# Recommender forward pass: sums of the third and fourth block of retrieved rows made by VectorE from batches instead of by adding transfers

### Which function is being tuned?

```python
mask = (sequence_ids != 0)[..., None]
gathered = item_embeddings[jnp.clip(sequence_ids - 1, 0)]
seq_emb = jnp.where(mask, gathered, 0.0)
denom = jnp.maximum(mask.sum(axis=1), 1)
pooled = seq_emb.sum(axis=1) / denom
user_rep = pooled @ W_rec.T + b_rec
retrieved = item_embeddings[retrieved_indices].mean(axis=1)
concat = jnp.concatenate([user_rep, retrieved], axis=1)
gate = jax.nn.sigmoid(concat @ gate_W.T + gate_b)
fused = gate * user_rep + (1.0 - gate) * retrieved
logits = fused @ proj_W.T + proj_b          # 2048 x 12500
```

### Which lines change?

Only blocks 0 and 1 still use adding transfers. Blocks 2 and 3 are gathered in batches as the others are, which makes 50 batches and 48 sums more. The lanes' slots, four groups, are handed to the batches once both lanes have been stored. The sums of the passes are 46, 48 and 74 (they were 26, 26 and 74), which leaves 168 sums for the logits (162 before), at 7 in 10 steps instead of 2 in 3. The three reloads in GpSimd's order come at index 102, 159 and 261 of the batches, instead of 61, 110 and 212.

```diff
-SUMMED = 4
+SUMMED = 2
...
-ADDS_PASS = (0, 26, 52, 126)
+ADDS_PASS = (0, 46, 94, 168)
...
         free = deque((group, None) for group in range(LANES * lane, GROUPS))
-        free += [(group, ("lane", 1)) for group in range(lane, LANES * lane)]
+        free += [(group, ("lane", group // lane)) for group in range(LANES * lane)]
         free.append((GROUPS, ("low",)))
...
-                if done == ADDS_PASS[2] + 4:
-                    free += [(group, ("lane", SUMMED - 1)) for group in range(lane)]
                 if done == ADDS_PASS[3]:
                     free += [(GROUPS + 1 + a, ("cvt",)) for a in range(3)]
...
-            turns = 1 if block < LANES else block - LANES + 2
+            turns = 1
             return 16 * turns * len(range(a, K, LANE))
...
-            return min(len(pl.adds), ADDS_PASS[NG - 1] + max(0, n - 3) * 2 // 3)
+            return min(len(pl.adds), ADDS_PASS[NG - 1] + max(0, n - 3) * 7 // 10)
...
                 if index == 3:
                     store_lane(0)
                     store_lane(1)
-                for turn in range(turns):
-                    if index == 3 + 2 * turn:
-                        if turn == 0:
-                            wait_ret_stored(pool, 0)
-                        gather_lane(2, turn)
-                    if index == 34 + 3 * turn // 2:
-                        if turn == 0:
-                            wait_ret_stored(pool, 2)
-                        gather_lane(3, turn)
-                if index == 33:
-                    store_lane(2)
-                if index == 59:
-                    store_lane(3)
-                if index == 61:
+                if index == 102:
                     load_ret(0)
-                if index == 110:
+                if index == 159:
                     load_ret(1)
-                if index == 212:
+                if index == 261:
                     load_ret(2)
...
-                    if g >= 2 and i == 1:
-                        finish_lane(g)
```

More of the change, by code:

```diff
@@ L473, in store_lane @@
                 pool.wait_ge(lane_made, block + 1)
-                pool.dma_start(ret_dram[:, block], gathered[:, block % LANES * LANE if block < LANES else 0])\
+                pool.dma_start(ret_dram[:, block], gathered[:, block * LANE])\
                     .then_inc(lane_stored[block], 16)
             def gather_lane(block, turn):
-                lane = block if block < LANES else 0
+                lane = block
                 for n in range(turn * LANE, min(turn * LANE + LANE, K)):
@@ L613, in finish_lane @@
             def finish_lane(block):
-                at = (block if block < LANES else 0) * LANE
+                at = block * LANE
                 for a in range(LANE):
```

### Where does the old version spend its time?

The page is one execution under the profiler, slowest core; times in us unless marked ns, Lnnn a source line. Parts: engine busy times, 40 slices in busy tenths (PEclk is TensorE's granted clock), DMA queues, the critical chain, the costliest instruction groups (busy, mean ns, idle before and its releaser), DMA issues.

```text
span 2204.4 us, 31419 instructions
## 1 busy us (share of the span) xinstructions
PE 2113.1 (96%) x12548; PEld 1084.0 (49%) x12548; DVE 1556.0 (71%) x1751; ACT 763.9 (35%) x972; POOL 1119.2 (51%) x830
## 2 busy tenths in 40 slices
PE   5678999999999999999999999999999999999999
PEld 4554555555555554444444444444444444444444
DVE  8998998878787875363677775568578863655554
ACT  5866776445444542233211121121111221212111
POOL 5683553688568876776566665446466600000000
PEclk9669999999999999999999999999999999999999
DMA  8998997999789989887689897659699973766665
GB/s 306 335 239 256 306 333 261 268 252 255 228 236 246 247 250 385 262 326 276 226 293 324 290 317 236 238 204 325 229 316 343 374 237 104 239 227 228 233 219 177
DMA packets 221999, 586.77 MB, mean 266 GB/s; under 512 B 21792, under 2 KB 120992, under 8 KB 218528
## 3 DMA queue, kind: packets, MB, share of 16 engines
q0 software_dynamic: 77632, 218.16, 35.4%
q1 hardware_dynamic: 91424, 264.21, 34.7%
q10 hardware_dynamic: 52800, 102.41, 12.3%
HBM read 448.21 MB, written 136.48 MB: 265 GB/s over the span
## 4 chain that ended last, share of the span: by engine, by line
PE 80%; DVE 7%; POOL 7%; ACT 3%; issue 2%; DVEq 1%; DMA 1%; ACTq 0%
PE pooled_ps L1057 36%; PE pooled_ps L983 22%; PE count_ps L1057 9%; PE count_ps L965 6%; PE count_ps L1011 5%; POOL gathered L487 4%; POOL gathered L465 2%; PE count_ps L1001 2%; DVE row_hots L586 2%; ACT counts L808 2%; DVE keys L588 2%; ACT counts L802 0%; DVE gathered L628 0%; DVE counts L639 0%; DVE counts L637 0%
## 5 line engine op out<-in xcount | busy, mean ns | idle before, releaser
L983 PE MATMUL pooled_ps<-mid,ring 128*128 128x512 f16 x3136 | 730.1, 381 | 6.5 <-ACT mid L826 4.8
L465 POOL DMA_INDIRECT gathered<-emb,ret_rows x466 | 576.5, 1237 | 284.3 <-DVE gathered L628 132.4
L983 PEld LDWEIGHTS pooled_ps<-mid,ring 128*128 128x128 f16 x3136 | 293.5, 98 | 320.5 <-issue 17.0
L778 DVE SCALAR_TENSOR_TENSOR ring<-pooled_ps,out_scale,counts 128x500 f32<-128x500 f32 x320 | 234.6, 736 | 277.0 <-PE pooled_ps L1057 272.4
L1057 PE MATMUL pooled_ps<-counts,keys 128*128 128x500 f16 x1920 | 418.3, 375 | 0.9 <-DVE mid L611 0.9
L1057 PE MATMUL pooled_ps<-counts,mid 128*128 128x500 f16 x1920 | 412.8, 374 | 2.2 <-DVE counts L668 2.2
L487 POOL DMA_INDIRECT gathered<-emb,ret_rows x184 | 344.6, 1873 | 136.3 <-ACT ring L816 63.0
L586 DVE TENSOR_TENSOR row_hots<-pair_columns,keys 128x2048 f16<-128x2048 f16 x256 | 312.8, 1222 | 85.0 <-PE count_ps L965 83.9
L965 PE MATMUL count_ps<-keys,row_hots 128*128 128x98 f16 x4096 | 278.4, 223 | 62.1 <-DVE keys L588 47.1
L965 PEld LDWEIGHTS count_ps<-keys,row_hots 128*128 128x128 f16 x4096 | 248.8, 106 | 140.8 <-DVE keys L588 61.8
L884 ACT ACTIVATE counts<-counts,strip_scale 128x2000 f16<-128x2000 f32 x75 | 147.0, 1960 | 483.7 <-PE pooled_ps L1057 288.5
(11 more groups left out here) (101 smaller groups left out, 1058.8 us busy)
## 6 DMA issues: line engine op xcount, KB each, us to landing
logits<-ring ACTq DMA_DIRECT2D x100, 1000.0 KB, 6.3
ring<-emb_parts SPq DMA_DIRECT2D x147, 512.0 KB, 5.6
counts<-proj_t SPq DMA_DIRECT2D x75, 1000.0 KB, 5.7
counts<-emb SPq DMA_DIRECT2D x14, 1792.0 KB, 10.5
emb_parts<-ring SPq DMA_DIRECT2D x49, 512.0 KB, 6.7
mid<-emb SPq DMA_DIRECT2D x46, 512.0 KB, 8.1
counts<-proj_b SPq DMA_DIRECT2D x75, 250.0 KB, 3.9
gathered<-emb,ret_rows POOLq DMA_INDIRECT x666, 5.9
```

The source lines that it names most:

```text
L465: pool.indirect_dma_start(slots[group][:, a], None, source, column(block, r * SLOT + a))\
L778: dve.scalar_tensor_tensor(rows[:, r % ROW_SLOTS, v], logit_ps[n % BANKS][:, 0:W], out_scale[:, t % 2, j // GROUP_BLOCKS:j // GROUP_BLOCKS ...
L983: last = pe.matmul(pooled_ps[:, m], ring_v[:, p % RING, c, part, m * P:(m + 1) * P], cvt[:, p % CVT, c], start=(i == 0 and c == 0 and part ...
```

### What were the times without the change?

| | |
|---|---|
| time, median of 3 | 2205.3 us (2203.98 to 2207.1) |
| the profiled execution | time 2206.17 us, span 2204.4 us |
| TensorE (PE) busy | 2113.1 us, 96% |
| VectorE (DVE) busy | 1556.0 us, 71% |
| ScalarE (ACT) busy | 763.9 us, 35% |
| GpSimd (POOL) busy | 1119.2 us, 51% |
| VectorE busy from 500 to 850 us | 275.83 of 350 us |
| TensorE's waits from 250 to 1200 us | 6.0 us for one-hot tiles, 4.8 us for widened counts, 0.9 us else |
| mean granted clock | 0.977 |
| plain gathers | 466 into `gathered`, mean 1237 ns of GpSimd, and 98 into `counts`, 1149 ns |
| adding gathers | 184, mean 1873 ns of GpSimd |
| VectorE's sums of batches | 1225 ns each |

### What happened to the run time?

The edit cost 1.3% of the run time.

The changed kernel takes 2233.37 us (median of 6, 2232.69 to 2235.35) against 2205.15 us before (median of 6, 2202.16 to 2207.43). The ratio is 1.0130, 95% interval 1.0117 to 1.0143: 28.2 us slower. The profiled execution took 2231.7 us, with a span of 2230.0 us against 2204.4.

A forecast was written before the change was run, and what follows sets the result against it. The prediction took TensorE, busy 96% of the span, to bound the kernel almost everywhere. It summed 2205.3 + 11 + 8 - 1 = 2223.3, so 2223 us, with a range of 2211 to 2232 us.

The forecast's parts named there:

- direction: Whole kernel: slower by over 0.2%, given a chance of 0.85.
- main step: GpSimd's order, last pass and logits: second and third reload issue behind later-freed gathers; TensorE waits some 11 and 8 us.
- 19 us for the two waits: TensorE's transposes after pair 33 of the last pass and step 112 of the logits: waits of 11 and 8 us.
- 8.7 us from issue to landing: Second reload, last pass: issued at 1002.9 or near 1005, landing near 1012 to 1014.
- The forecast issue of the second, 1002.9: Second reload, last pass: one sum (1.2) and two gathers (2.5) later; near 1005 if GpSimd lags.
- The step that failed: Second and third passes: 48 VectorE sums of 1.23 us replace 92 adding transfers under TensorE, -3 to +3 us.
- The way to the other side: Reloads and VectorE: fewer queue bytes, waits under 3 us together, 8 us given back, 2200 us; faster by over 0.2%: 0.07.

### Why was the prediction wrong?

**Its direction and its main step were right.** It said that the change puts the second and third reload of stored sums behind gathers that wait for later sums (the second behind sum 146, due in pair 33 of the last pass, the third behind the sum of step 109 of the logits), so that TensorE's transposes wait for them. They do, 8.4 us after pair 33 of the last pass and 6.3 us after step 112 of the logits. Fetching blocks that were stored earlier, and so taking the lateness away, brought the time from 2233.4 to 2214.9 us. Making only these two reloads late in the kernel before cost 19 us (2223.9 against 2204.8). The lateness is the main cause, with 18.4 of the 28.2 us.

**That its 19 us for the two waits met 18.4 is luck, from two terms that were off.** Waits of 11 and 8 us were forecast, with 8.7 us from issue to landing; the waits were 8.4 and 6.3, together 14.7. From the start of the issue to the first transpose 7.2 and 8.2 us passed (1011.95 to 1019.12, 1405.31 to 1413.48), and the third reload was issued some 1 us earlier against TensorE's progress than forecast. (The forecast issue of the second, 1002.9, is 1002.6 by its own terms, 998.94 + 1.2 + 2.5.) What the prediction left out made up for it: late in each wait the granted clock fell to half, 1.2 GHz, and stayed there for 6.8 us, 2.7 us (first) and 4.3 us (second) of it behind the wait. The mean clock from 1014 to 1034 us, and the same stretch with the reload early:

```profile
1014.00:1034.00 20.00, 14.88 (x73) 7.94 (x74) 4.90 (x4) 7.71 (x10) 12.46 (x13) 0.83 0.81 268
```

```profile
1014.00:1034.00 20.00, 20.00 (x86) 9.88 (x84) 8.59 (x14) 7.05 (x9) 15.47 (x15) 1.00 0.90 310
```

With the drop the two stretches cost 9.9 and 8.5 us. The Trainium skill, "TensorE: Matmul & The Clock Gate", Part 1, says that the gate sets the clock by how busy the engine has lately been; by that rule a wait can cost more than its own length, and the trace agrees (4.51 us for 16 matmuls behind the first wait, 3.62 elsewhere).

**The step that failed is the price of the 48 sums more.** They were put at -3 to +3 us, and at -1 in the sum, since VectorE was busy only 79% from 500 to 850 us and TensorE waited 11.7 us in all from 250 to 1200. With the reloads early the kernel still was 10 us slower than before (2214.9 against 2204.8). The average hid a local limit, which makes about half of this. In pair 8 of a pass VectorE makes a reciprocal, and with two slots for one-hot tiles it can't work far enough ahead to cover it. The kernel before, around it in the second pass:

```profile
414.51 1.23 DVE L586 TENSOR_TENSOR row_hots<-pair_columns,keys 128x2048 f16<-128x2048 f16 x1 [0.34 <-PE count_ps L965]
...
416.71 1.23 DVE L628 TENSOR_TENSOR gathered<-gathered 128x1024 f32<-128x1024 f32 x1
...
418.80 3.35 DVE L601 RECIPROCAL recip<-recip 128x512 f32<-128x512 f32 x1
...
425.00 0.55 PE L965 MATMUL count_ps<-keys,row_hots 128*128 128x98 f16 x8 [2.11 <-DVE keys L588]
```

and the changed kernel:

```profile
413.27 1.23 DVE L571 TENSOR_TENSOR row_hots<-pair_columns,keys 128x2048 f16<-128x2048 f16 x1 [0.38 <-PE count_ps L948]
...
415.47 1.22 DVE L613 TENSOR_TENSOR gathered<-gathered 128x1024 f32<-128x1024 f32 x1
...
418.81 1.23 DVE L613 TENSOR_TENSOR gathered<-gathered,mid 128x1024 f32<-128x1024 f32 x1
...
420.90 3.35 DVE L586 RECIPROCAL recip<-recip 128x512 f32<-128x512 f32 x1
...
427.10 0.55 PE L948 MATMUL count_ps<-keys,row_hots 128*128 128x98 f16 x8 [2.96 <-DVE keys L573]
```

Before, sums came in pairs 5 and 7, and VectorE still waited for TensorE (0.34 us, at 414.51) between them. Now pair 6 has one as well (415.47), there is no such wait after 413.27, and the reciprocal starts 2.1 us later than before, 0.9 more than the 1.2 us that TensorE was already behind. TensorE's wait grows from 2.1 to 3.0 us. The clock falls behind it, which it did not behind the 2.1, and each of the two passes loses 2.5 us: 0.9 by the longer wait, the rest by 3.4 us at half clock.

Leaving out the sums of pairs 7 and 8 and making them up in pairs 18 and 28 removed both the longer wait (1.65 us) and the drop, and took the time from 0.46% over the kernel before to 0.16%. Against TensorE's progress before, a pass now loses 1.0 us in place of 2.5, as the moved sums cost something where they went; the other 2.6 of the 5.6 us between the profiles of these two kernels lie in drops of the clock elsewhere. Making them up in pairs 9 and 10 instead removed nothing (0.51%), as it put a wait of 2.0 us and a drop where VectorE was still behind.

The way to the other side that the prediction named, queues with fewer bytes and 8 us given back by VectorE's waits for rows, did not come: the software queue moved the same 218.16 MB. The idle time of VectorE ahead of its sums that a gather ended did fall, from 50.5 to 32.4 us, but TensorE waited for no gather in either trace, so nothing came back.

**What is left open.** The last 0.16% is not taken apart. Of the 8.4 us by which the profile with the early reloads is behind, 5.0 come at the two reciprocals. The trace shows new waits of 0.9 and 0.7 us at the start of the third pass, where two sums and the closing of a block come together; they were not tried by themselves. In the changed kernel's profile the clock also fell behind a wait of 2.49 us in the last pass that the kernel before has too, without a drop, 1.6 us that no part of the change explains. Nor can the 1.2 us of the first pass be put down to the change: the kernel before with its reloads late is the same program up to there, and its profile is 2.7 us ahead behind the first pass and 3.6 us at 950 us.

### What carries over to other kernels?

When work is renumbered, count for each load not when its data is ready but behind which other item its issue now stands in the engine's order: here a batch's wait for a sum that came four pairs or four steps later cost 18 us of 28. Set spare time of a helping engine against the places where it is already late (its longest waits), not against its mean busy share: with a sum in each pair ahead of a 3.4 us reciprocal TensorE lost 2.5 us there, and with two of the sums made up ten and twenty pairs later 1.0 us. Made up at once they gained nothing: a catch-up has to wait until the engine is ahead again.

### What did the runs show of the hardware?

Whether a short wait of TensorE costs its own length or some 1.7 us more (half of 3.4 us at half clock) hung on little. Behind waits of 2.1 and 1.65 us at the reciprocal the granted clock stayed at 2.4 GHz in the profiled executions. Behind waits of 2.0 us (the sums of pairs 7 and 8 made up in pairs 9 and 10), 2.96 and 3.01 us it was 1.2 GHz for 3.4 us, with those of 6.3 and 8.4 us for 6.8 us, and with one of 9.6 us (the reloads late in the kernel before) for 13.7 us. One wait of 2.49 us in the last pass is in all six profiled kernels: three have a drop behind it (the changed kernel, the one with early reloads, the one with the sums made up in pairs 9 and 10), three have none. One of 3.15 us in the logits, which ends between 1465 and 1492 us, is in all six as well: 6.8 us at half clock in two of them, the kernel before among these, 3.4 in three, none in one. A wait of 2.61 us in the changed kernel's logits had none either. So the length of a wait alone does not decide it.

An adding gather took GpSimd 1.90 us in the changed kernel, a plain one into the same tile 1.33 us (means). With 92 fewer adding ones the share of the software queue fell from 35.4 to 32.2% at the same bytes. TensorE waited for no gather in either trace, so there was nothing for this to give back.
